# A decoder layer on one core: the calls of every engine written out one by one, five kinds of work moved between VectorE and GpSimd, and bias rows made in four passes

## The chip, the cores and the metric

The kernel runs on one core of a Trainium2 chip. The metric is the device time of one execution in microseconds, from several runs of which the median is given. One execution was also profiled; all rows below are of that one. Engines are named as in the profile: PE (TensorE matmuls), PEld (its weight loads), DVE (VectorE), ACT (ScalarE), POOL (GpSimd), SP (SyncE, which here only issues DMAs).

## What is computed

One decoder layer over 16 sequences of 128 tokens and 256 channels, in float32, layer norm after each of three blocks:

```python
q, k, v = x @ Wq.T + bq, x @ Wk.T + bk, x @ Wv.T + bv      # 16 query heads, 4 key heads, 16 wide
q, k = rope(rms_norm(q)) * gain, rope(rms_norm(k))
a = softmax(causal(q @ k.T / 4)) @ v @ Wo.T + bo
x1 = layernorm(x + a)
# a scan over the 128 tokens, per channel, keys from x1 and values from the context
x2 = layernorm(x1 + wkv(decay, first, k=x1, v=ctx))
h = relu(x2 @ sign(up).T * up_scale)
out = layernorm(x2 + (h @ sign(down).T * down_scale) * out_scale)
```

## The kernel before

The 16 sequences are taken as eight pairs p = 0 to 7 (`T` = 2 sequences at a time), and each pair passes through a chain of calls, each a small Python function that waits on semaphores and issues one to sixteen instructions. In order of the chain, with the engine and line where a step below needs it:

- `project` (PE, L305 and L311): q, k and v into PSUM, the bias added by a matmul of ones with `bias_rows`, three rows that hold the bias as three bf16 parts. `split_biases` (DVE, L904 to L919) makes these rows once, in seven passes on three partitions.
- `take_heads`, `squares`, `take_values`, `first_guess` (ACT); `head_sums`, `rope_cosines`, `rope_sines` (DVE); `rope_sum` (POOL, L813, tile `rot`); `newton_rms` (POOL); `scale_heads` (DVE, L1013, tile `qn`); `high_heads` (ACT), `low_heads` and `swap_keys` (DVE, tile `stack`).
- `head_rows` (SP, L237): a transposing DMA from `stack` to `rows`.
- `scores`, four times (PE, L348 and L352), `exps` (ACT, L653), `products` and two sets of transposes (PE), `attend_norm` (DVE), `project_out` (PE), `residual` and `moments` 0 (DVE), `inverse_root` 0 (POOL), `normed` 0 (POOL, L845, tile `x1`).
- `x1_to_channels` (PE), `keys` (ACT), `keys_by_context` (POOL, L820, tile `ke`), `scan` (DVE, L1083, tile `state`), `mix` (DVE, L1093), `log_den` and `first_rec` (ACT), `den_by_rec` (POOL), `num_by_rec`, `refine`, `add_mixed` (DVE; L1147, L1103, L1110), `mixed_to_tokens` (PE), `moments` 1 (DVE), `inverse_root` 1 (POOL), `normed` 1 (DVE, L1075, from PSUM).
- `x2_to_channels` (PE), `high_x2` (ACT), `low_x2` (DVE); then for n = 0 to 3 `ffn_up` (PE, L500), `relu` and `high_bits` (ACT), `low_bits` (tile `hid_lo`: POOL L833 for n = 0, 2, 3, DVE L1125 for n = 1), `ffn_down` (PE, L521); `scale_out` and `add_out` (DVE, L1131 and L1139, the latter into the single tile `r3`), `moments` 2, `inverse_root` 2, `normed` 2 (POOL, L845, tile `outb`), `store` (SP, L258).

Every engine runs its own program in order, and each program is a loop of steps: step i holds a fixed list of calls for pairs at fixed distances (on DVE the rope of pair i-2, the attention of i-4, the scan of i-5, the output of i-8). The list is the same in all steps; calls of pairs that do not exist fall away at both ends. PSUM has eight banks; several uses share one, and a matmul that takes over a bank waits for the last reader of the use before it (`PJ`, `AC`, `WO`, ... at L167 to L171 say which bank is whose). SP too is a loop: in a step it stores, loads the context, transposes heads, loads x and loads xT, three pairs ahead.

```python
LO_POOL, LO_DVE = (0, 2, 3), (1,)
PJ, AC, WO, X1, ZT, X2, DN = 2, 2, 4, 0, 4, 1, 5
PV = (1, 5)
UP = (4, 3, 1, 2)
SC = 6
```

Of the kernel before, what the change touches and what calls it, by code (L numbers as in the profile page):

```python
# [27 lines left out]
VW = 32  # L28
HB = REP + 1
# [16 lines left out]
def build(nc, x, xT, ctxT, wqkv, biases, gains, wo, decay_in, first_in, up, down, up_s, down_s, out_s,  # L46
          rope_cos, rope_sin, ident_in, pick_in, out):
    with ExitStack() as ctx:  # L48
# [3 lines left out]
        def sem(name):  # L52
# [6 lines left out]
        bias_in = sb("bias_in", [3, E + D])  # L59
        bias_hi = sb("bias_hi", [3, E + D], BF16)  # L60
        bias_r1 = sb("bias_r1", [3, E + D])
        bias_mid = sb("bias_mid", [3, E + D], BF16)
        bias_r2 = sb("bias_r2", [3, E + D])
        bias_a = sb("bias_a", [3, E + D])
        bias_b = sb("bias_b", [3, E + D])
        bias_rows = sb("bias_rows", [3, E + D], BF16)
        pick = sb("pick", [3, 3])
        ones_b = sb("ones_b", [3, 128], BF16)
# [95 lines left out]
            x2hi_done=1, x2lo_done=1, hid_done=8, hidhi_done=4, hidlo_done=3, lodve_done=1,  # L164
            o3_done=1, r3_done=1, bn3=2, ag3=2, ve3=1, rs3=1, out_done=2)

        LO_POOL, LO_DVE = (0, 2, 3), (1,)  # L167
# [12 lines left out]
        ones_ready = sem("ones_ready")  # L180
        pads_ready = sem("pads_ready")
# [32 lines left out]
        MIXER_SET = 9  # L214

# [3 lines left out]
        def _(sp):  # L219
            sp.dma_start(xT_sb[:, 0], xT[0]).then_inc(moved["xT_in"][0], 16)  # L220
            sp.dma_start(wqkv_sb[:], wqkv).then_inc(project_in, 16)
            sp.dma_start(bias_in[:], biases.partition_broadcast(3)).then_inc(bias_in_done, 16)
            sp.dma_start(pick[:], pick_in).then_inc(bias_in_done, 16)
# [40 lines left out]
            def step(i):  # L264

                if active(i - 7):
                    store(i - 7)
                if 2 <= i - 1 < PAIRS:
                    next_ctx(i - 1)
                if active(i):  # L270
                    head_rows(i)
                if 2 <= i < PAIRS:
                    next_x(i)
                if 2 <= i + 3 < PAIRS:
                    next_xT(i + 3)

            for i in range(-1, 15):
                step(i)
# [4 lines left out]
        def _(pe):  # L283
            guard_flag = []

            def project(p):
# [4 lines left out]
                if active(p - 6):  # L291
                    done(pe, "hid_done", p - 6, 8)
                elif active(p - 3):
                    done(pe, "attT_out", p - 3)
                elif active(p - 1):
                    done(pe, "qk_out", p - 1)
                    done(pe, "v_out", p - 1)
                if active(p - 6):
                    done(pe, "hid_done", p - 6, 4)
                elif active(p - 1):  # L300
                    done(pe, "qk_out", p - 1)
                    done(pe, "v_out", p - 1)
# [4 lines left out]
                if p == 0:  # L307
                    pe.wait_ge(bias_ready, 7)
                    pe.wait_ge(ones_ready, 3)
# [4 lines left out]
            def row_scores(p):  # L314

                landed(pe, "rows_in", p)
                freed(pe, "probs_done", p)
                q = rows[:, p % 2]
                for n in range(T * KVH):
# [4 lines left out]
                    nc.tensor.matmul(banks[:, SC], id_b[:], maskq_sb[:].rearrange("p j s -> p (j s)"),  # L324
                                     start=True, stop=False)
                    for j in range(REP):
                        for m, kb in enumerate((HB * t + REP, T * HB + t)):
                            mm = nc.tensor.matmul(banks[:, SC, j * S:(j + 1) * S], q[r:r + VW, HB * t + j, :],
                                                  q[r:r + VW, kb, :], start=False, stop=(j == REP - 1 and m == 1))
                    mm.then_inc(sems["rows_mm"], 1)  # L330
                done(pe, "rows_max", p)
                nc.tensor.transpose(banks[0:T * H, SC + 1, 0:S], row_max[:].rearrange("p n j -> p (n j)"), id_f[:])\
# [3 lines left out]
            def scores(p, m, guarded):  # L336
# [3 lines left out]
                if m == 0:  # L340
                    landed(pe, "rows_in", p)
                    freed(pe, "probs_done", p)
                else:
                    done(pe, "probs_done", p, m)
                for k, kb in enumerate((HB * t + REP, T * HB + t)):
                    for s in range(2):
                        r = VW * (2 * b + s)
                        nc.tensor.matmul(banks[:, SC + s], q[r:r + VW, kb, :],  # L348
                                         q[r:r + VW, HB * t:HB * t + REP, :].rearrange("p j s -> p (j s)"),
                                         start=(k == 0), stop=False)  # L350
                for s in range(2):
                    mm = nc.tensor.matmul(banks[:, SC + s], id_b[:], mask_sb[:].rearrange("p j s -> p (j s)"),  # L352
                                          start=False, stop=not guarded)
                    if guarded:
                        for j in range(REP):
                            h = (2 * m + s) * REP + j
                            mm = nc.tensor.matmul(banks[:, SC + s, j * S:(j + 1) * S],
                                                  id_f[:, h:h + 1].to_broadcast([128, S]), shift[:],
                                                  start=False, stop=(j == REP - 1))
                    mm.then_inc(sems["scores_mm"], 1)  # L360

            def products(p, t):
# [4 lines left out]
                if t == 0:  # L367
                    if active(p - 3):
                        done(pe, "x2lo_done", p - 3)
                    elif active(p - 4):  # L370
                        done(pe, "hid_done", p - 4, 6)
# [154 lines left out]
            def body(i, guarded):  # L526
# [42 lines left out]
                if active(i):  # L569
                    project(i)  # L570
# [696 lines left out]
```

## Time and profile before

| what | value |
|---|---|
| median of 3 runs (lowest to highest) | 253.75 us (253.46 to 255.29) |
| the profiled execution: its time, its span | 255.29 us, 253.5 us |
| mean granted TensorE clock | 0.894 |
| busy in the span: PE, DVE, ACT, POOL | 191.3, 171.3, 135.7, 160.5 us |
| HBM traffic | 9.29 MB read, 2.10 MB written |

The span runs from the first to the last instruction; 1.8 us of the execution lie around it. Busy times of an engine are those in which at least one of its instructions runs. An idle stretch is put down to the instruction that released the engine.

### The profile page before, as it was taken

Reading aid. Unit: us, or ns where it says so; the run is one execution under the profiler, and the core shown is the slowest. Engines: PE = TensorE matmul, PEld = TensorE weight load, DVE = VectorE, ACT = ScalarE, POOL = GpSimd, SP = SyncE. Lnnn points to the kernel's source line nnn. Section 1 sums busy time; section 2 is a strip of 40 time slices with the busy share of each in tenths; the row PEclk is TensorE's granted clock in tenths of the full one; section 3 lists DMA queues with packets and bytes.
Section 4 is the critical chain, followed back from the end, with each engine's and each line's share of the span. In section 5 each row is a group of like instructions: output and inputs, shape, how many; then the busy total and the mean of one; then the engine's idle time right before and its main releaser. Section 6 shows DMA issues by size and latency. Waiting matters only on the chain. (4 is left out here: it accounts for less than half of the span.)

```text
span 253.5 us, 3738 instructions
## 1 busy us (share of the span) xinstructions
PE 191.3 (75%) x1161; PEld 113.8 (45%) x1176; DVE 171.3 (68%) x325; ACT 135.7 (54%) x246; POOL 160.5 (63%) x195
## 2 busy tenths in 40 slices
PE   2554698998797899599989784999949761969360
PEld 1231143535244366355645551567537650657340
DVE  2966206678968957976898689368838829944540
ACT  2232527985654879157937681479536452365500
POOL 7642204093693698388649984774892897495855
PEclk9957569999979999799999997699997998699975
DMA  4795031421701801130140114011010000010111
GB/s 113 185 421 150 0 69 41 70 86 44 134 13 45 134 14 41 33 76 3 43 85 27 41 41 87 23 42 43 5 41 3 0 6 35 3 41 0 41 41 43
DMA packets 19212, 14.98 MB, mean 59 GB/s; under 512 B 14313, under 2 KB 14569, under 8 KB 18924
## 3 DMA queue, kind: packets, MB, share of 16 engines
q1 hardware_dynamic: 19180, 14.53, 21.5%
q8 instruction: 22, 0.36, 0.6%
q14 instruction: 10, 0.08, 0.1%
HBM read 9.29 MB, written 2.10 MB: 45 GB/s over the span
## 5 line engine op out<-in xcount | busy, mean ns | idle before, releaser
L833 POOL TENSOR_TENSOR hid_lo<-hid,hid_hi 128x512 f16<-128x512 f32 x24 | 33.6, 1404 | 20.1 <-ACT hid_hi L714 20.0
L521 PE MATMUL banks<-dn_sb,hid_hi 128*128 128x256 bf16 x128 | 34.2, 301 | 13.3 <-DVE hid_lo L1125 13.0
L653 ACT ACTIVATE probs<-banks 128x1024 f32<-128x1024 f32 x32 | 32.7, 1023 | 19.8 <-PE banks L352 19.8
L305 PE MATMUL banks<-wqkv_sb,xT_sb 128*128 128x384 f32 x64 | 29.0, 610 | 9.0 <-DMA wqkv_sb<-wqkv_dram 4.6
L521 PE MATMUL banks<-dn_sb,hid_lo 128*128 128x256 bf16 x128 | 34.1, 300 | 0.0
L707 ACT ACTIVATE hid<-banks,ups_man 128x256 f32<-128x256 f32 x64 | 26.9, 474 | 12.7 <-PE banks L500 12.4
L500 PE MATMUL banks<-x2hi,up_sb 128*128 128x256 f16 x128 | 31.8, 287 | 0.0
L500 PE MATMUL banks<-x2lo,up_sb 128*128 128x256 f16 x128 | 31.7, 286 | 0.0
L348 PE MATMUL banks<-rows 32*128 32x512 f16 x128 | 21.0, 409 | 13.5 <-DMA rows<-stack 6.0
L827 POOL TENSOR_TENSOR newt<-ratio,rec 128x512 f32<-128x512 f32 x8 | 10.2, 1269 | 26.9 <-ACT rec L692 26.9
L845 POOL TENSOR_SCALAR x<-r,mv,rstd 128x256 f32<-128x256 f32 x16 | 24.1, 1513 | 0.8 <-POOL rstd L787 0.8
L305 PEld LDWEIGHTS banks<-wqkv_sb,xT_sb 128*128 128x128 f32 x64 | 15.6, 250 | 19.7 <-issue 15.7
L813 POOL TENSOR_TENSOR rot<-rope_a,rope_b 128x640 f32<-128x640 f32 x8 | 12.3, 1540 | 18.4 <-DVE rope_a L993 18.4
L787 POOL TENSOR_TENSOR rstd<-veps,half_neg 128x2 f32<-128x2 f32 x24 | 22.4, 932 | 2.0
L521 PEld LDWEIGHTS banks<-dn_sb,hid_hi 128*128 128x128 f16 x128 | 13.9, 108 | 18.7 <-DVE hid_lo L1125 15.0
L1083 DVE TENSOR_TENSOR_SCAN state<-dec_sb,ke 128x1032 f32<-128x1032 f32 x8 | 20.3, 2539 | 0.3
L714 ACT ACTIVATE hid_hi<-hid 128x512 f16<-128x512 f32 x32 | 20.2, 632 | 0.5
L845 POOL TENSOR_SCALAR outb<-r,mv,rstd 128x256 f32<-128x256 f32 x16 | 19.5, 1225 | 0.4 <-POOL rstd L787 0.4
L352 PE MATMUL banks<-mask_sb,id_b 128*128 128x512 bf16 x49 | 17.5, 417 | 2.6 <-issue 2.6
L1139 DVE TENSOR_TENSOR r<-o,x 128x512 f32<-128x512 f32 x8 | 7.7, 962 | 16.4 <-POOL outb L845 16.3
L381 PE MATMUL banks<-probs,v_sb 128*32 128x512 f32 x128 | 18.4, 626 | 0.0
L613 ACT ACTIVATE qk<-banks 128x640 f32<-128x640 f32 x8 | 5.6, 702 | 20.6 <-PE banks L311 20.6
(107 smaller groups left out, 394.0 us busy)
## 6 DMA issues: line engine op xcount, KB each, us to landing
xT_sb<-xT_dram SPq DMA_DIRECT2D x8, 256.0 KB, 3.3
x_sb<-x_dram SPq DMA_DIRECT2D x8, 256.0 KB, 4.4
ctxT_sb<-ctxT_dram SPq DMA_DIRECT2D x8, 256.0 KB, 2.7
out_dram<-outb SPq DMA_DIRECT2D x8, 256.0 KB, 2.0
up_f<-up_dram SPq DMA_DIRECT2D x1, 1024.0 KB, 7.6
dn_f<-down_dram SPq DMA_DIRECT2D x1, 1024.0 KB, 9.6
wqkv_sb<-wqkv_dram SPq DMA_DIRECT2D x1, 384.0 KB, 3.3
wo_sb<-wo_dram SPq DMA_DIRECT2D x1, 256.0 KB, 3.8
```

Of the source, the lines that this page charges most:

```text
L305: nc.tensor.matmul(banks[:, PJ + t, 0:E], xT_sb[:, p % 2, c, t, :], wqkv_sb[:, c, :], start=(c == 0), stop=False)
L348: nc.tensor.matmul(banks[:, SC + s], q[r:r + VW, kb, :], q[r:r + VW, HB * t:HB * t + REP, :].rearrange("p j s -> p (j s)"), start=(k == 0) ...
L381: nc.tensor.matmul(banks[r:r + VW, PV[t], :], v_sb[:, p % 2, t, g, :], probs[:, KVH * t + g].rearrange("p j s -> p (j s)"), start=True, st ...
L500: mm = nc.tensor.matmul(banks[:, UP[n], s * T * S:(s + 1) * T * S], up_sb[:, c, j * 128:(j + 1) * 128], part[:, c, :, :].rearrange("p t s ...
L521: mm = nc.tensor.matmul(banks[:, DN, t * D:(t + 1) * D], part[:, j, t * S:(t + 1) * S], dn_sb[:, j, :], start=(j == 0 and t == 0 and m == ...
L653: nc.scalar.activation(probs[:, 2 * m:2 * m + 2].rearrange("p n j s -> p n (j s)"), banks[:, SC:SC + 2], ACT.Exp).then_inc(sems["probs_don ...
L707: nc.scalar.activation(hid[:, j, :], banks[:, UP[n], (j % 2) * T * S:(j % 2 + 1) * T * S], ACT.Relu, scale=ups_man[:, j:j + 1]).then_inc(s ...
L714: nc.scalar.activation(hid_hi[:, 2 * n:2 * n + 2], hid[:, 2 * n:2 * n + 2], ACT.Copy)\
L787: nc.gpsimd.tensor_tensor(rstd[n][:], veps[n][:], half_neg[:], ALU.pow)\
L833: nc.gpsimd.tensor_tensor(hid_lo[:, 2 * n:2 * n + 2], hid[:, 2 * n:2 * n + 2], hid_hi[:, 2 * n:2 * n + 2], ALU.subtract).then_inc(sems["hi ...
L845: nc.gpsimd.tensor_scalar(to[:, t], rows_of[:, t, :], mv[n][:, t, 0:1], rstd[n][:, t:t + 1], ALU.subtract, ALU.mult).then_inc(sems[name], 1)
L1083: nc.vector.tensor_tensor_scan(state[:, 1:2 * W + 1], dec_sb[:].rearrange("p c a t s -> p (c a t s)"), ke[:].rearrange("p c a t s -> p (c ...
```

## The change

1. **Written-out programs.** The loops of SP, PE, ACT, POOL and DVE are replaced by lists of calls, one line for each call and pair, with orders of their own. PE's part has eight blocks, `from_scores_0` to `from_scores_7`, each once for a guarded and once for an unguarded softmax; before, each loop step had these two forms.
2. **Banks.** The uses are dealt to the PSUM banks anew, and the waits for a bank stand as single lines in front of the call.
3. **Engines.** `rope_sum`, `keys_by_context`, `normed` 0 and `normed` 2 go from POOL to DVE, with the instructions unchanged in shape. `low_bits` 1 goes from DVE to POOL, and `low_bits` 2 from POOL to DVE. Each n of `low_bits` has a semaphore of its own, and `relu` n waits for `low_bits` n of the pair before only, not for all four.
4. **Bias rows.** The bias is broadcast to 97 partitions, and four passes leave its three bf16 parts on partitions 0, 64 and 96 (0 to 63 hold the first part, 64 to 95 the second); `ones_b` is zero but for these three rows. The 3x3 tile `pick` and its DMA are gone.

```diff
-        PJ, AC, WO, X1, ZT, X2, DN = 2, 2, 4, 0, 4, 1, 5
-        PV = (1, 5)
-        UP = (4, 3, 1, 2)
-        SC = 6
+        PJ, AC, WO, X1, ZT, X2, DN = 1, 3, 3, 4, 5, 5, 1
+        PV = (0, 3)
+        UP = (5, 2, 0, 2)
+        SC = (6, 6, 6, 6)
...
+            next_xT(2)
+            next_xT(3)
+            next_xT(4)
+            head_rows(0)
+            head_rows(1)
+            next_xT(5)
+            head_rows(2)
...
+            project(0)
+            pe.wait_ge(sems["qk_out"], 1)
+            pe.wait_ge(sems["v_out"], 1)
+            project(1)
+            pe.wait_ge(sems["qk_out"], 2)
+            pe.wait_ge(sems["v_out"], 2)
+            project(2)
...
-                freed(act, "hidlo_done", p)
-                freed(act, "lodve_done", p)
+                freed(act, f"lo{n}_done", p)
...
+            take_heads(0)
+            squares(0)
+            take_values(0)
+            first_guess(0)
+            take_heads(1)
+            take_values(1)
+            high_heads(0)
...
-                nc.vector.tensor_copy(bias_hi[:], bias_in[:]).then_inc(bias_ready, 1)
+                nc.vector.tensor_copy(bias_rows[:], bias_in[:]).then_inc(bias_ready, 1)
                 dve.wait_ge(bias_ready, 1)
-                nc.vector.tensor_tensor(bias_r1[:], bias_in[:], bias_hi[:], ALU.subtract).then_inc(bias_ready, 1)
+                nc.vector.tensor_tensor(bias_rest[:], bias_in[:], bias_rows[:], ALU.subtract).then_inc(bias_ready, 1)
                 dve.wait_ge(bias_ready, 2)
-                nc.vector.tensor_copy(bias_mid[:], bias_r1[:]).then_inc(bias_ready, 1)
+                nc.vector.tensor_copy(bias_rows[64:BR], bias_rest[64:BR]).then_inc(bias_ready, 1)
                 dve.wait_ge(bias_ready, 3)
...
+                nc.vector.tensor_tensor(bias_rows[96:BR], bias_rest[96:BR], bias_rows[96:BR], ALU.subtract)\
                     .then_inc(bias_ready, 1)
```

DVE's list from the scan of pair 0 to that of pair 1, and its end:

```diff
+            scan(0)
+            low_heads(3)
+            mix(0)
+            swap_keys(3)
+            rope_sines(4)
+            rope_cosines(4)
+            residual(1)
...
+            moments(0, 1, r1)
+            num_by_rec(0)
+            head_sums(4)
+            refine(0)
+            add_mixed(0)
+            normed(0, 1, r1, x1, "x1_done")
+            attend_norm(2, 0)
+            attend_norm(2, 1)
+            rope_sum(4)
+            keys_by_context(1)
+            scale_heads(4)
+            scan(1)
...
+            low_bits(6, 2)
+            low_x2(7)
+            moments(2, 5, r3)
+            normed(2, 5, r3, outb[:, 1], "out_done")
+            scale_out(6)
+            add_out(6)
+            moments(2, 6, r3)
+            low_bits(7, 2)
+            normed(2, 6, r3, outb[:, 0], "out_done")
+            scale_out(7)
+            add_out(7)
+            moments(2, 7, r3)
+            normed(2, 7, r3, outb[:, 1], "out_done")
```

PE's list at the end of the last block:

```diff
+                pe.wait_ge(sems["x2lo_done"], 8)
+                ffn_up(7, 0)
+                pe.wait_ge(sems["hid_done"], 56)
+                ffn_up(7, 1)
+                ffn_down(6, 3)
+                pe.wait_ge(sems["hid_done"], 54)
+                ffn_up(7, 2)
+                pe.wait_ge(sems["hid_done"], 60)
+                ffn_up(7, 3)
+                pe.wait_ge(sems["o3_done"], 7)
+                ffn_down(7, 0)
+                ffn_down(7, 1)
+                ffn_down(7, 2)
+                ffn_down(7, 3)
```

## Rows read from the trace of the kernel before

**Rows 1.** Stretches: busy time of each engine, granted clock (PEclk), DMA.

```profile
core 0: us, PE busy (x) PEld busy (x) DVE busy (x) ACT busy (x) POOL busy (x), PEclk, DMA share, GB/s
0.00:59.70 59.70, 41.09 (x171) 17.03 (x175) 32.87 (x71) 29.39 (x47) 26.24 (x52) 0.83 0.42 120
59.70:210.60 150.90, 126.94 (x827) 78.90 (x837) 114.96 (x216) 92.06 (x170) 106.96 (x117) 0.94 0.19 45
210.60:253.50 42.90, 23.28 (x164) 17.86 (x164) 23.45 (x39) 14.28 (x29) 27.30 (x27) 0.81 0.07 25
```

**Rows 2.** Waits, whole span: who waited for whom, total us, times, longest.

```profile
DVE r L1139 <- POOL outb L845: 16.3, 6, 4.1
PE banks L521 <- DVE hid_lo L1125: 13.0, 5, 4.1
DVE qn L1013 <- POOL rscale L866: 12.1, 8, 5.3
```

**Rows 3.** POOL by line, 59.7 to 210.6: count | busy us, mean ns | idle before.

```profile
L833 POOL TENSOR_TENSOR hid_lo<-hid,hid_hi 128x512 f16<-128x512 f32 x17 | 24.0, 1416 | 15.5 <-ACT hid_hi L714 15.5
L845 POOL TENSOR_SCALAR x<-r,mv,rstd 128x256 f32<-128x256 f32 x14 | 20.7, 1483 | 0.6 <-POOL rstd L787 0.6
L845 POOL TENSOR_SCALAR outb<-r,mv,rstd 128x256 f32<-128x256 f32 x8 | 9.7, 1225 | 0.0
L820 POOL TENSOR_TENSOR ke<-ke,ctxT_sb 128x512 f32<-128x512 f32 x7 | 7.6, 1092 | 0.0
L813 POOL TENSOR_TENSOR rot<-rope_a,rope_b 128x640 f32<-128x640 f32 x4 | 6.2, 1540 | 0.0
```

**Rows 4.** DVE by line and shape, whole span, same columns.

```profile
L1075 DVE TENSOR_SCALAR x<-banks,mv,rstd 128x256 f32<-128x256 f32 x16 | 7.9, 537 | 4.8 <-POOL rstd L787 4.8
L1147 DVE TENSOR_TENSOR guess<-ratio,rec 128x512 f32<-128x512 f32 x8 | 7.6, 951 | 0.0
L1013 DVE TENSOR_TENSOR qn<-rot,rscale 128x640 f32<-128x640 f32 x8 | 7.5, 934 | 12.1 <-POOL rscale L866 12.1
L945 DVE TENSOR_SCALAR dsc_b<-dsc_b,osc_b 128x256 f32<-128x256 f32 x1 | 0.4, 374 | 0.0
```

**Rows 5.** Single lines: the hid_lo subtraction on both engines, ns min/median/max.

```profile
L1125 DVE TENSOR_TENSOR hid_lo<-hid,hid_hi x8: 664/1144/1641, 103.4 to 238.5; 128x512 f16<-128x512 f32 x8
L833 POOL TENSOR_TENSOR hid_lo<-hid,hid_hi x24: 1152/1162/2537, 91.3 to 238.1; 128x512 f16<-128x512 f32 x24
```

**Rows 6.** Timeline of the start: start us, us, engine, line, what.

```profile
10.63 0.49 PE L311 MATMUL banks<-bias_rows,ones_b 3*128 3x384 bf16 x2 [1.15 <-DVE bias_rows L919]
15.56 4.53 PE L305 MATMUL banks<-wqkv_sb,xT_sb 128*128 128x384 f32 x8 [4.43 <-ACT v_sb L622]
17.30 0.82 DVE L1013 TENSOR_TENSOR qn<-rot,rscale 128x640 f32<-128x640 f32 x1 [0.98 <-POOL rscale L866]
20.10 1.50 SPq L237 DMA_TRANSPOSE rows<-stack  x1
23.90 1.03 PE L348 MATMUL banks<-rows 32*128 32x512 f16 x4 [3.39 <-DMA rows<-stack]
31.92 4.81 PE L305 MATMUL banks<-wqkv_sb,xT_sb 128*128 128x384 f32 x8
...
48.02 2.74 PE L305 MATMUL banks<-wqkv_sb,xT_sb 128*128 128x384 f32 x8
```

**Rows 7.** Timeline of the end, same columns.

```profile
210.63 3.25 DVE L1083 TENSOR_TENSOR_SCAN state<-dec_sb,ke 128x1032 f32<-128x1032 f32 x1
240.22 0.28 PE L521 MATMUL banks<-dn_sb,hid_hi 128*128 128x256 bf16 x1 [3.73 <-DVE hid_lo L1125]
244.72 0.69 DVE L1131 TENSOR_TENSOR o<-banks,dsc_b 128x512 f32<-128x512 f32 x1 [3.61 <-PE banks L521]
248.56 2.43 POOL L845 TENSOR_SCALAR outb<-r,mv,rstd 128x256 f32<-128x256 f32 x2 [0.20 <-POOL rstd L787]
```

More of the change, by code:

```diff
@@ L28 @@
 VW = 32
+BR = 97
 HB = REP + 1
@@ new lines, in _ @@
+            normed(0, 2, r1, x1, "x1_done")
+            add_mixed(1)
+            attend_norm(3, 0)
+            attend_norm(3, 1)
+            rope_cosines(5)
+            keys_by_context(2)
+            rope_sum(5)
+            scale_heads(5)
+            scan(2)
+            low_heads(5)
+            moments(1, 1, z)
+            mix(2)
+            residual(3)
+            swap_keys(5)
+            moments(0, 3, r1)
+            low_bits(0, 2)
+            num_by_rec(2)
+            normed(1, 1, z, x2[:, 1], "x2_done")
@@ new lines, in _ @@
+            with dve.If(guard_flag[0]):
+                row_maxima(5)
+            rope_cosines(6)
+            refine(2)
+            head_sums(6)
+            low_x2(1)
+            rope_sines(6)
+            attend_norm(4, 0)
+            add_mixed(2)
+            normed(0, 3, r1, x1, "x1_done")
+            attend_norm(4, 1)
+            rope_sum(6)
+            keys_by_context(3)
+            scale_heads(6)
+            scan(3)
+            low_heads(6)
+            mix(3)
+            moments(1, 2, z)
@@ new lines, in _ @@
+            residual(4)
+            scale_out(0)
+            add_out(0)
+            normed(1, 2, z, x2[:, 0], "x2_done")
+            swap_keys(6)
+            with dve.If(guard_flag[0]):
+                row_maxima(6)
+            num_by_rec(3)
+            moments(2, 0, r3)
+            low_x2(2)
+            refine(3)
+            moments(0, 4, r1)
+            add_mixed(3)
+            rope_cosines(7)
+            head_sums(7)
+            low_bits(1, 2)
+            normed(0, 4, r1, x1, "x1_done")
@@ new lines, in _ @@
+            attend_norm(5, 0)
+            attend_norm(5, 1)
+            normed(2, 0, r3, outb[:, 0], "out_done")
+            rope_sines(7)
+            keys_by_context(4)
+            rope_sum(7)
+            scan(4)
+            scale_heads(7)
+            mix(4)
+            low_heads(7)
+            scale_out(1)
+            moments(1, 3, z)
+            swap_keys(7)
+            add_out(1)
+            moments(2, 1, r3)
+            residual(5)
+            normed(1, 3, z, x2[:, 1], "x2_done")
@@ new lines, in _ @@
+            with dve.If(guard_flag[0]):
+                row_maxima(7)
+            moments(0, 5, r1)
+            num_by_rec(4)
+            low_x2(3)
+            refine(4)
+            add_mixed(4)
+            attend_norm(6, 0)
+            normed(0, 5, r1, x1, "x1_done")
+            low_bits(2, 2)
+            attend_norm(6, 1)
+            keys_by_context(5)
+            scan(5)
+            normed(2, 1, r3, outb[:, 1], "out_done")
+            mix(5)
+            moments(1, 4, z)
+            scale_out(2)
@@ new lines, in _ @@
+            add_out(2)
+            num_by_rec(5)
+            residual(6)
+            normed(1, 4, z, x2[:, 0], "x2_done")
+            moments(0, 6, r1)
+            refine(5)
+            moments(2, 2, r3)
+            add_mixed(5)
+            attend_norm(7, 0)
+            normed(0, 6, r1, x1, "x1_done")
+            low_x2(4)
+            attend_norm(7, 1)
+            low_bits(3, 2)
+            keys_by_context(6)
+            normed(2, 2, r3, outb[:, 0], "out_done")
+            scan(6)
@@ new lines, in _ @@
+            moments(1, 5, z)
+            mix(6)
+            scale_out(3)
+            add_out(3)
+            residual(7)
+            normed(1, 5, z, x2[:, 1], "x2_done")
+            moments(0, 7, r1)
+            num_by_rec(6)
+            moments(2, 3, r3)
+            refine(6)
+            add_mixed(6)
+            normed(0, 7, r1, x1, "x1_done")
+            low_x2(5)
+            low_bits(4, 2)
+            keys_by_context(7)
+            normed(2, 3, r3, outb[:, 1], "out_done")
+            scan(7)
```

1132 lines of the change are left out of this document (766 added, 366 removed).

## The prediction, made before the changed kernel ran

> **What bounds the kernel now.** I read the stretches first, then the waits, then the two engines that exchange work, then the start and the end of the timeline. I cut the span where the scan of a pair starts on DVE (L1083), because this call stands in the middle of a pair's chain: A runs from 0 to the scan of pair 0 at 59.7, B from there to the scan of pair 7 at 210.6, C from there to the end [rows 1]. The reader should see that no engine is full anywhere. In B, the long middle of 150.9 us, PE is busy for 126.94, POOL for 106.96, DVE for 114.96, ACT for 92.06 [rows 1]: 84, 71, 76 and 61 per cent. So B is not bound by one engine's work but by calls that stand behind others in a queue. The waits say which: DVE's `add_out` waits 16.3 us for POOL's `outb` (the single tile `r3` is not free before `normed` 2 of the last pair is done), PE waits 13.0 us for the one `hid_lo` that DVE makes, because that call stands behind the scan or behind `add_out`, and DVE waits 12.1 us for `rscale`, which POOL makes after `rope_sum` [rows 2]. All three are orders or POOL's slowness, not bandwidth: the DMA share in B is 0.19 [rows 1].
>
> **Stretch B, part by part.** Four kinds of calls come to DVE. Going by the new list between its scan(0) and its scan(7), these are `rope_sum` for pairs 4 to 7, `keys_by_context` for 1 to 7, `normed` 0 for 1 to 7 and `normed` 2 for 0 to 3. The prices are the nearest DVE rows. `rope_sum` has the shape and the two SBUF inputs of L1013, 0.934 us [rows 4]: 4 x 0.934 = 3.7. `keys_by_context` has those of L1147, 0.951 [rows 4]: 7 x 0.951 = 6.7. `normed` is two 128x256 instructions a call, 11 x 2 = 22, and DVE never did them out of SBUF here; the same operation out of PSUM takes 0.537 (L1075), a one-scalar one between SBUF tiles 0.374 (L945) [rows 4]. I take 0.374, as source and result lie in SBUF: 22 x 0.374 = 8.2, with 11.8 as the other end. Together 3.7 + 6.7 + 8.2 = 18.6, and DVE's work in B becomes 114.96 + 18.6 = 133.6 us. The exchange of `low_bits` 1 against 2 changes no count on either engine.
>
> POOL loses 20.7 + 9.7 + 7.6 + 6.2 = 44.2 us in B [rows 3] and falls to about 63, which leaves it less than half busy: the wait for `rscale` loses its cause, and so does the one for `outb`. PE's work stays at 126.94: the matmuls are the same (97 rows in place of 3 change neither columns nor count), and the granted clock of 0.94 leaves little to win [rows 1]. So DVE becomes the fullest engine, PE stands right below it, and B can't be much under 127.
>
> How full does DVE get? I stepped the new list from scan(0) to scan(1). After `mix(0)` come `swap_keys`, two rope calls, `residual(1)` and `moments` before `num_by_rec(0)` asks for ACT's two short functions; `num_by_rec` and `head_sums(4)` cover POOL's `den_by_rec` before `refine(0)`; `normed` 0 comes four calls after its moments, `scale_heads(4)` six after `head_sums(4)`. I found no call there that would wait for something late, and none in the next two periods that I stepped more coarsely. So I give DVE 4.4 us of idle time in B: 133.6 + 4.4 = 138. The low end is 127 (PE alone), the high end 150.9 (no gain).
>
> **The lock between the two engines.** One thing can spoil this. The same `hid_lo` subtraction takes 0.664 to 1.641 us on DVE and 1.152 to 2.537 on POOL [rows 5]: when both work at once, each can hold the other for about a whole instruction. The 133.6 holds this delay at today's rate, since L1013 and L1147 are means. With 44.2 of POOL's 106.96 us gone I expect less of it, and book no gain for that. The Trainium skill ("SBUF — State Buffer", section "Who interferes with whom") states why: VectorE and GpSimd share one port pair under an exclusive lock, which a VectorE instruction takes when it has two SBUF inputs or is a `tensor_scalar` between SBUF tiles in a two-port mode. By that rule all four kinds that move to DVE become holders of the lock, which speaks against the change; the trace agrees that the delay exists, with 1.641 against 0.664 and 2.537 against 1.152.
>
> **Stretch A.** The bias chain no longer ends after `project(0)`: the bias matmul's wait of 1.15 us goes [rows 6], so `project(0)` ends near 10.0. On ACT `take_values(0)` now stands ahead of `first_guess(0)`, so `project(1)` can start about 1.8 us later, at 11.8, not at 15.56 [rows 6]. That wins little, because the first scores hang on `rows`: `scale_heads(0)` starts at 17.30, the transposing DMA at 20.10, the first scores at 23.90 [rows 6]. `scale_heads(0)` gets no earlier by more than some tenths, for `small_constants` now stands in front of it on DVE. And on SP `head_rows(0)` is put behind `next_xT(4)`, which waits for `project(2)`. A project takes 4.53 to 4.81 us at the low clock and 2.74 at the high one, plus 0.49 for the bias [rows 6]. With about 1.1 us between two of them (two ACT copies), `project(2)` ends at 11.8 + 5.0 + 1.1 + 5.0 = 22.9, or at 11.8 + 3.2 + 1.1 + 3.2 = 19.3. So `rows` comes 2.8 us later or not later at all. Against this, the project of 4.81 us that stood among the scores of pair 0 at 31.92 [rows 6] is out of the way. The bounds are -4.8 and +2.8; I take 0, A = 59.7. The shorter bias chain by itself is thus worth nothing: the rope chain of pair 0 covers it.
>
> **Stretch C.** After the scan of pair 7 comes its feed-forward part, then the output. Three items go. PE waits 3.73 us at 240.22 for a `hid_lo` on DVE, which stood behind `add_out`, which waited for `outb` [rows 7]; in the new list it is made by POOL, and DVE's own is queued behind calls that need no `outb`. The last `normed` takes 2.43 us on POOL [rows 7], on DVE 2 x 0.374 = 0.75: 1.7. The scan at 210.63 takes 3.25 us beside POOL's `hid_lo` [rows 7]; I take 1.0 less for it and its like. 42.9 - 3.7 - 1.7 - 1.0 = 36.5. The low end is 34 (the other `hid_lo` wait in C goes too), the high end 42.9.
>
> **The sum.** 59.7 + 138 + 36.5 = 234.2 us of span. The profiled execution took 255.29 with a span of 253.5, so 1.8 lies around it: 236.0. That execution lies 1.5 above the median of 253.75, so I predict 236.0 - 1.5 = 234.5, a ratio of 0.924.
>
> **Rivals.**
> 1. *B does not shrink* (247.4 = 59.7 + 150.9 + 36.5 + 0.3). Two in-order engines that are both nearly full stall each other. For: today's PE is 84 per cent busy in B and DVE 76. Against: the named waits of rows 2 lose their causes. Chance 0.18.
> 2. *The lock* (251). POOL's 24 `hid_lo` each take 2.537 instead of 1.162, as some do today [rows 5], and half of it reaches `ffn_down`: 24 x 1.375 x 0.5 = 16.5 on top of 234.5. This is what the skill's rule would do if DVE, now the fuller engine, always came first. Against: POOL has less than half the work, and DVE has fewer of its instructions to collide with. Chance 0.09.
> 3. *Slower* (271). DVE gets the moved 18.6 us but is no better filled than the 76 per cent of today: 133.6 / 0.76 = 175 in B. It decides from a fill below 85 per cent on (133.6 / 0.85 = 157, which eats C's gain). The place is PE's queue, where `x2_to_channels` and `products` wait for DVE's `normed` 1 and `residual`, and DVE in turn for PE's transposes. Chance 0.08.
> 4. *The start comes late* (237.3): `rows` of pair 0 waits for `project(2)` at the low clock, +2.8. Chance 0.10.
>
> **How the numbers follow.** The forecast has 0.55. It and rivals 1 and 4 hold 0.83; their ends are 224 (B at 127: 59.7 + 127 + 36.5 + 0.3 = 223.5) and 250 (rival 1 with 2.6 more for A or C). The likeliest case alone spans 224 to 243. One per cent of 253.75 is 2.5, about what runs of this kernel can tell apart. Faster by over 1% (under 251.2) are the forecast, rivals 1 and 4 and a quarter of rival 2: 0.85. Within 1%: the rest of rival 2, 0.07. Slower: rival 3, 0.08.
>
> **What would show it.** Right: scan(7) starts near 198, DVE is over 90 per cent busy between the two scans, POOL under 50; the waits DVE on `outb` and PE on DVE's `hid_lo` are gone; the last `normed` takes under 1 us on DVE. Wrong: DVE under 85 per cent in B with PE waiting for it; POOL's `hid_lo` at 2 us and more in the mean; `normed` on DVE over 0.54; the first scores after 27.

## The result and the profile after

The changed kernel takes 260.76 us (median of 12 runs, 256.37 to 264.28) against 253.13 for the kernel before (12 runs, 250.53 to 255.29): a ratio of 1.022 [1.017, 1.028]. Executions come in a faster and a slower state: the ratio is of the faster ones alone, for the changed kernel 5 of the 12 with a median of 258.57, which stands for it below, and its profiled execution is a slower one. The changed kernel is slower, though the interval leaves open whether by more than 2 per cent, and it was forecast 234.5 us, a ratio of 0.924. The profiled execution took 262.25 us, with a span of 260.4 and a mean granted clock of 0.866, where before it was 0.894.

The stretches, cut as in [rows 1] at the scans of pair 0 and pair 7 (columns: us, then busy us and count of PE, PEld, DVE, ACT, POOL, then granted clock, DMA share, GB/s):

```profile
0.00:76.80 76.80, 46.35 (x165) 18.77 (x170) 33.95 (x80) 28.09 (x45) 18.79 (x44) 0.76 0.33 97
76.80:222.50 145.70, 120.02 (x782) 74.40 (x790) 122.93 (x242) 88.31 (x163) 58.10 (x80) 0.93 0.18 44
222.50:260.40 37.90, 27.73 (x216) 22.27 (x216) 27.39 (x56) 18.56 (x39) 20.15 (x22) 0.86 0.09 35
```

Stretch A grew from 59.7 to 76.8, B shrank from 150.9 to 145.7, C from 42.9 to 37.9. So the end gained most of what was predicted, the middle less than half of it, and the start lost more than both gained. The span came out 26.2 us over the 234.2 that was worked out: 17.1 in A, 7.7 in B, 1.4 in C.

What the change meant to remove is gone, and other waits stand in its place. From the waits of the changed kernel:

```profile
POOL veps L1188 <- DVE mv L1480: 53.6, 15, 18.3
...
DVE prec L1452 <- PE banks L376: 21.0, 7, 8.9
...
PE banks L345 <- issue: 15.5, 6, 3.9
...
DVE bias_rows L1323 <- DMA bias_in<-biases_dram: 13.1, 1, 13.1
...
DVE ke L1565 <- issue: 8.8, 4, 4.4
```

Of the three waits of [rows 2] only 0.8 us of the one for `rscale` is left. POOL waits for DVE now, which costs nothing by itself, as POOL is 37 per cent busy. Two rows are new costs on the path: DVE waits 13.1 us for the bias to arrive, and PE stands still before `scores` (L345) in six places, for nothing that the profile can name. DVE in turn waits for PE's transposes (L376), and before `keys_by_context` (L1565) for nothing that has a name; between the two scans these two are 9.0 and 8.8 us.

**The start.** The timeline of the changed kernel, to be read against [rows 6]:

```profile
1.64 0.32 SPq L218 DMA_DIRECT2D bias_in<-biases_dram  x1
...
7.39 1.85 SPq L222 DMA_DIRECT2D xT_sb<-xT_dram  x1
...
14.75 0.49 DVE L1323 CAST bias_rows<-bias_in 97x640 bf16<-97x640 f32 x1 [13.09 <-DMA bias_in<-biases_dram]
...
18.18 0.82 PE L313 MATMUL banks<-bias_rows,ones_b 97*128 97x384 bf16 x2 [8.31 <-DVE bias_rows L1329]
...
27.88 2.82 PE L307 MATMUL banks<-wqkv_sb,xT_sb 128*128 128x384 f32 x8 [1.01 <-ACT qk L877]
30.54 0.49 PE L313 MATMUL banks<-bias_rows,ones_b 97*128 97x384 bf16 x2
31.43 1.63 SPq L232 DMA_TRANSPOSE rows<-stack  x1
35.50 1.03 PE L345 MATMUL banks<-rows 32*128 32x512 f16 x4 [4.47 <-DMA rows<-stack]
```

The bias is asked for at 1.64 and is there only at 14.7; in the trace its 97 packets of 2,560 bytes arrive one after another, one in about 0.10 us, the last at 14.2. The bias matmul starts at 18.18, where it was 10.63. The transposing DMA then goes out at 31.43, just after `project(2)` has ended: on SP it is queued behind `next_xT(4)`, which waits for that. The first scores start at 35.50 instead of 23.90.

**The blocks.** From PE's timeline, the start of four of the eight blocks `from_scores_0` to `from_scores_7`, and the one block that starts behind a `project`:

```profile
72.21 0.61 PE L345 MATMUL banks<-rows 32*128 32x512 f16 x4 [2.61 <-issue]
...
89.22 0.61 PE L345 MATMUL banks<-rows 32*128 32x512 f16 x4 [2.49 <-issue]
...
107.71 0.61 PE L345 MATMUL banks<-rows 32*128 32x512 f16 x4 [3.95 <-issue]
...
131.68 1.03 PE L345 MATMUL banks<-rows 32*128 32x512 f16 x4 [3.09 <-issue]
...
152.69 4.44 PE L307 MATMUL banks<-wqkv_sb,xT_sb 128*128 128x384 f32 x8
156.97 0.49 PE L313 MATMUL banks<-bias_rows,ones_b 97*128 97x384 bf16 x2
157.39 1.07 PE L368 MATMUL banks<-probs,v_sb 128*32 128x512 f32 x8
158.39 0.60 PE L345 MATMUL banks<-rows 32*128 32x512 f16 x4
```

With those at 51.82 (1.42) and 180.45 (1.96) the six stalls make the 15.5 us of the waits. One more of the kind, 2.10 us at 55.28 before transposes (L376), lies inside the second block, 3.5 us behind its start. Each block stands in an If/Else of its own, one form for the guarded softmax and one for the unguarded. The seventh, at 158.39, does not stall: when its branch is reached, PE still has `project(7)` and a group of `products` to do. In the kernel before, `project` stood at the end of each step's list, and PE has one such stall, right after a step that has no `project` any more:

```profile
156.93 1.03 PE L348 MATMUL banks<-rows 32*128 32x512 f16 x4 [2.81 <-issue]
```

### The profile page after: what moved, and what is told of

It is laid out like the page before. It is cut to its first block and busy times, and to the rows that moved or that the text cites. A ratio compares the mean times of both kernels' runs of the same rounds, so it can differ in the third digit from the quotient of the medians.

```text
span 260.4 us, 3757 instructions
## 1 busy us (share of the span) xinstructions
PE 194.1 (75%) x1162; PEld 115.4 (44%) x1176; DVE 184.3 (71%) x374; ACT 135.0 (52%) x246; POOL 97.0 (37%) x146
## 5 line engine op out<-in xcount | busy, mean ns | idle before, releaser
L1222 POOL TENSOR_TENSOR hid_lo<-hid,hid_hi 128x512 f16<-128x512 f32 x24 | 32.2, 1341 | 36.9 <-ACT hid_hi L977 36.9
L345 PE MATMUL banks<-rows 32*128 32x512 f16 x128 | 22.8, 438 | 23.9 <-issue 15.5
L307 PE MATMUL banks<-wqkv_sb,xT_sb 128*128 128x384 f32 x64 | 30.5, 635 | 7.2 <-DMA wqkv_sb<-wqkv_dram 4.4
L449 PE MATMUL banks<-dn_sb,hid_hi 128*128 128x256 bf16 x128 | 31.0, 282 | 1.5 <-DVE o L1548 0.8
L449 PE MATMUL banks<-dn_sb,hid_lo 128*128 128x256 bf16 x128 | 31.0, 282 | 0.0
L1188 POOL TENSOR_SCALAR veps<-mv 128x2 f32<-128x2 f32 x24 | 9.1, 379 | 54.5 <-DVE mv L1480 53.6
L350 PE MATMUL banks<-mask_sb,id_b 128*128 128x512 bf16 x50 | 18.7, 436 | 2.6 <-issue 2.6
L345 PEld LDWEIGHTS banks<-rows 32*128 32x128 f16 x128 | 3.9, 95 | 37.4 <-issue 24.1
L1191 POOL TENSOR_TENSOR rstd<-veps,half_neg 128x2 f32<-128x2 f32 x24 | 19.2, 799 | 2.1
L368 PE MATMUL banks<-probs,v_sb 128*32 128x512 f32 x128 | 18.6, 661 | 1.3 <-ACT probs L917 1.2
L1452 DVE RECIPROCAL prec<-banks 128x16 f32<-128x16 f32 x16 | 4.0, 251 | 21.0 <-PE banks L376 21.0
L436 PEld LDWEIGHTS banks<-x2hi,up_sb 128*128 128x128 f16 x128 | 13.5, 106 | 5.2 <-DVE x2lo L1534 1.6
```

The costliest lines, as they stand in the source:

```text
L307: nc.tensor.matmul(banks[:, PJ + t, 0:E], xT_sb[:, p % 2, c, t, :], wqkv_sb[:, c, :], start=(c == 0), stop=False)
L345: nc.tensor.matmul(banks[:, SC[m] + s], q[r:r + VW, kb, :], q[r:r + VW, HB * t:HB * t + REP, :].rearrange("p j s -> p (j s)"), start=(k == ...
L350: mm[s] = nc.tensor.matmul(banks[:, SC[m] + s], id_b[:], mask_sb[:].rearrange("p j s -> p (j s)"), start=False, stop=not guarded)
L368: nc.tensor.matmul(banks[r:r + VW, PV[t], :], v_sb[:, p % 2, t, g, :], probs[:, KVH * t + g].rearrange("p j s -> p (j s)"), start=True, st ...
L436: mm = nc.tensor.matmul(banks[:, UP[n], s * T * S:(s + 1) * T * S], up_sb[:, c, j * 128:(j + 1) * 128], part[:, c, :, :].rearrange("p t s ...
L449: mm = nc.tensor.matmul(banks[:, DN, t * D:(t + 1) * D], part[:, j, t * S:(t + 1) * S], dn_sb[:, j, :], start=(j == 0 and t == 0 and m == ...
```

## The experiments

Theory: the time is lost in two places, the bias transfer and SP's order at the start, and the branch at each block's start wherever PE has nothing queued. Rivals: PE and DVE stall each other as two nearly full engines do (rivals 1 and 3 of the prediction), or the new order is bad in itself.

**The bias part alone, both ways.** In the changed kernel, the old three rows with `pick` and seven passes:

```diff
-            sp.dma_start(bias_in[:], biases.partition_broadcast(BR)).then_inc(bias_in_done, 16)
+            sp.dma_start(bias_in[:], biases.partition_broadcast(3)).then_inc(bias_in_done, 16)
+            sp.dma_start(pick[:], pick_in).then_inc(bias_in_done, 16)
```

> The changed kernel with the bias part undone: three partitions, the pick tile and seven passes, as before. Theory (the bias arrives late): in the changed kernel the 97 packets of 2,560 bytes run one behind the other, 0.10 us each, and DVE's first bias pass starts at 14.75 us instead of 4.75; project(0) has to wait 8.3 us for it. Undone, the first scores start near 28 instead of 35.5 and the time falls by 7 to 8 us, to about 253. Rival (the start is late because of the orders, head_rows behind next_xT(4)): the bias matmul ends early, but the first scores move by less than 3 us and the time stays within 3 us of 260.

Measured: 254.81 us (253.57 to 256.31), 1.017 [1.001, 1.032] against before. The first scores start at 31.39, 4.1 us earlier, and the time is 3.8 below 258.57, half of the 7 to 8 expected. The result lies between the theory and the rival: the late bias is one cause of the late start and not the only one, as `project(2)` now waits 3.33 us for its `xT`.

In the kernel before, the new bias part alone, on 97 partitions:

> The kernel before with the bias part alone: 97 partitions and four passes. Theory (late bias): bias_rows are ready at 18 instead of 10.6, every later stage moves by about 7.5 us, time 260 to 261. Rival (the new orders made the start sensitive, the old ones absorb it): under 256.

Measured: 261.12 us (259.18 to 263.04), 1.045 [1.031, 1.060], 7.3 us over the 253.83 of the kernel before on that chip. Its timeline:

```profile
14.60 0.49 DVE L906 CAST bias_rows<-bias_in 97x640 bf16<-97x640 f32 x1 [12.94 <-DMA bias_in<-biases_dram]
...
18.03 0.82 PE L306 MATMUL banks<-bias_rows,ones_b 97*128 97x384 bf16 x2 [8.08 <-DVE bias_rows L912]
```

So this part of the change is a loss in the old order too, as large as the theory said.

**Why it arrives so late.** The same four passes, with the broadcast to 112 partitions, of which 97 are used; then to 113:

```diff
-        bias_in = sb("bias_in", [BR, E + D])
+        bias_in = sb("bias_in", [112, E + D])
...
-            sp.dma_start(bias_in[:], biases.partition_broadcast(BR)).then_inc(bias_in_done, 16)
+            sp.dma_start(bias_in[:], biases.partition_broadcast(112)).then_inc(bias_in_done, 16)
```

> The changed kernel with one size changed: the bias is broadcast to 112 partitions, not 97; the passes still work on 97. Theory (97 packets can't be dealt evenly to the 16 DMA engines and so go through one; 112 can): the first bias pass starts near 5 us, and the time falls by 8 to 10 us, to about 252. Rival (the amount of data takes the time, 0.10 us a packet whatever the count): 112 packets end 1.5 us later than 97, the first bias pass starts near 16, and the time rises by 1.5 us.

> The changed kernel with 113 partitions for the bias, a prime count like 97. Theory (an odd count leaves the packets in one row): packets of 2,560 bytes 0.10 us apart, the last near 4.3 + 113 x 0.10 = 15.7 us, DVE's first bias pass near 16. Rival (97 was unlucky for another reason, more partitions are fine): first pass near 6 as with 112.

Measured with 112: 256.55 us (253.73 to 261.32), 1.019 [0.997, 1.042]. The start of its timeline:

```profile
5.85 0.49 DVE L1323 CAST bias_rows<-bias_in 97x640 bf16<-97x640 f32 x1 [4.20 <-DMA bias_in<-biases_dram]
...
9.69 0.60 SPq L257 DMA_DIRECT2D dn_f<-down_dram  x1
...
11.04 16.59 SPq L238 DMA_DIRECT2D xT_sb<-xT_dram  x3
...
21.38 5.46 PE L307 MATMUL banks<-wqkv_sb,xT_sb 128*128 128x384 f32 x8 [6.09 <-DMA xT_sb<-xT_dram]
```

Measured with 113: 257.71 us (one run), and

```profile
16.29 0.49 DVE L1323 CAST bias_rows<-bias_in 97x640 bf16<-97x640 f32 x1 [14.63 <-DMA bias_in<-biases_dram]
```

More bytes arrive 9 us earlier when they go to 112 partitions, and one partition more puts them back: the number of partitions decides, not the size. The Trainium skill ("DMA: Bandwidth & Descriptors", section "Why a DMA increments its semaphore by 16 and not by 1") states that a DMA is split over the largest number of engines, up to 16, that divides the count of the slowest dimension: 16 for 112, and one for the primes 97 and 113. The trace agrees: from the first packet's start to the last one's end, 112 packets take from 3.8 to 5.5 us, 97 from 3.9 to 14.2, 113 from 4.0 to 15.7. An odd count that is no prime was not run, so that "odd" in the expectation is not shown.

The row at 21.38 shows what is late next. `xT` of pair 2 is issued on SP behind the two large feed-forward weights, `project(2)` waits 6.09 us for it, and the transposing DMA still waits for `project(2)`. So half of what the bias gave back is lost again: the bias matmul comes 8.3 us earlier (9.88), the first scores 4.2 (31.34). In the time little of it is left, some 2 us against 258.57, where the theory had 8 to 10.

**The branches.** First, no If/Else on PE at all, which leaves out the guarded softmax:

```diff
-            with pe.If(guard_flag[0]):
-                from_scores_0(True)
-            with pe.Else():
-                from_scores_0(False)
...
+            from_scores_0(False)
+            from_scores_1(False)
```

> The changed kernel without PE's choice between guarded and unguarded blocks: only the unguarded ones stand in its program, one behind the other (it leaves out the guarded softmax, which these inputs don't take). Theory (at six or seven of the eight block starts PE sits 1.4 to 4 us idle with no releaser, because nothing is queued behind the branch): these gaps go, and the time falls by 10 to 16 us, to 245 to 250. Rival (these gaps only hide waits for ACT and DVE that would come anyway): the gaps turn into waits with a name, and the time falls by less than 4 us.

Then one If/Else around all eight blocks, with nothing left out:

```diff
             with pe.If(guard_flag[0]):
-                from_scores_7(True)
+                all_blocks(True)
             with pe.Else():
-                from_scores_7(False)
+                all_blocks(False)
```

> The changed kernel with one choice between guarded and unguarded for all eight blocks together, nothing left out. Theory (each of the eight branches costs its own stall): one branch is left, in front of the first scores, where PE waits for rows anyway; the time is within 2 us of the run without branches, 231 to 235. Rival (the run without branches was faster because the guarded code was gone from the program): the time stays over 250.

Measured: without branches 232.84 us (230.01 to 233.32), 0.926 [0.911, 0.942]; with one branch 236.93 (236.33 to 237.06), the kernel before at 252.93 beside it. The first gained 25.7 us, where 10 to 16 had been expected; the second had been expected at 231 to 235 and came out 4.1 us above the first. Its first scores start 1.7 us later (36.10 and 34.37); why it is slower stays open. With nothing changed but the number of branches the kernel is 21.6 us faster than the changed one (258.57 - 236.93). The stretches of the kernel with one branch, cut at its own scans:

```profile
0.00:68.20 68.20, 41.99 (x166) 17.22 (x170) 33.93 (x80) 27.67 (x45) 18.79 (x44) 0.77 0.36 108
68.20:196.90 128.70, 114.66 (x781) 72.17 (x790) 122.79 (x241) 88.04 (x163) 57.62 (x80) 0.97 0.18 49
196.90:235.10 38.20, 27.91 (x216) 22.35 (x216) 27.46 (x56) 18.63 (x40) 20.14 (x22) 0.86 0.09 35
```

The two profiled spans differ by 25.3 us (260.4 - 235.1), of which some 4 belong to that one execution of the changed kernel, which took 262.25 and not 258.57. PE is busy 194.1 us in the one and 184.6 in the other, with the same matmuls but for a missing record or two: 9.5 us of the 25.3 are the same work taking longer, beside a granted clock of 0.93 against 0.97 in B. The other 15.8 are idle time of PE; the seven stalls are 17.6, and the waits for `rows`, the bias and the weights are together 1.7 longer with one branch, so this account closes. How much of the 9.5 us the stalls cause by themselves can't be told from one profiled execution of each.

For B the account is closer. DVE's busy time there is equal in both (122.93 and 122.79), so no work came or went; the 17.0 us between 145.7 and 128.7 are idle time of DVE, which falls from 22.8 to 5.9 us. Its 9.0 us of waits for PE's transposes are gone from B, and of the 8.8 before `keys_by_context` 1.5 are left. In B, DVE is 95 per cent busy now: that is rivals 1 and 3 gone.

The Trainium skill ("Runtime: NRT & Kernel Launch", section "Instruction fetch mechanics") states that a taken branch whose target is not in the window of instructions at hand makes the engine fetch that page by DMA before it can go on. The trace agrees as far as it reaches: the queue of instruction packets moves 23 packets of 16 KB in the changed kernel, 11 with one branch and 9 without, and in the changed kernel such packets begin 2.5 to 4.2 us before each of the stalled scores at 72.21 to 131.68 (at 69.7, 86.6, 103.5 and 129.0). The kernel before moves 22 of them with a single stall, so the fetch alone is not the loss.

**What covers a branch.** If it is queued work that hides a branch, the same order of calls with the blocks cut right behind `project(3)` to `project(7)` must lose most of its stalls:

```diff
-            def from_scores_0(guarded):
+            def part_0(guarded):
...
                 products(0, 1)
-
-            def from_scores_1(guarded):
-
                 pe.wait_ge(sems["probs_done"], 4)
...
                 project(3)
+
+            def part_1(guarded):
+
                 pe.wait_ge(sems["att_done"], 2)
```

> The changed kernel with the same order of all calls, but its blocks end elsewhere: right after project(3), (4), (5), (6) and (7), so six branches in place of eight, five of them with a project queued in front. Theory (a queued project hides the branch): no idle stretch of over 1 us at these five places, time 231 to 237. Rival (the number of branches decides, not what stands in front of them): six eighths of the loss stay, 253 to 256.

Measured: 240.66 us (239.26 to 241.72), 17.9 below the changed kernel (258.57), 3.7 above one branch, and 3.7 worse than the theory's upper end of 237. Three of the five places still stall by just over 1 us. In its timeline (with 1.04 at 139.17):

```profile
83.19 2.75 PE L307 MATMUL banks<-wqkv_sb,xT_sb 128*128 128x384 f32 x8
85.78 0.49 PE L313 MATMUL banks<-bias_rows,ones_b 97*128 97x384 bf16 x2
87.49 0.61 PE L345 MATMUL banks<-rows 32*128 32x512 f16 x4 [1.22 <-issue]
...
112.78 0.66 PE L376 MATMUL banks<-id_f,att_un 128*128 128x128 f32 x4 [1.19 <-issue]
```

Two more idle stretches, 0.74 at 90.67 and 1.13 at 142.44, lie some 3 us behind such a start, inside the block. A `project` at the high clock (2.75 us and 0.49 for the bias) is not quite enough to cover a branch. One of 4.44 with 0.49 and 1.07 behind it, in the changed kernel at 152.69, was. As an estimate from these rows, a branch takes a time that queued matmuls can cover: the matmuls that ran right before a stalled start, 0.6 to 2.8 us in the changed kernel and 3.1 to 3.2 here, and the stall behind them add up to 3.6 to 5.0 us each time. In the kernel before, 4.0 us of `ffn_down` and `project` (127.79 to 131.82) left no stall.

**The branches of the kernel before.** Its If/Else taken away, which again leaves out the guarded softmax:

> The kernel before without its branches on PE (nine loop steps with a guarded and an unguarded form; the guarded one is left out). Theory (each step ends with project, 2.7 to 4.8 us of queued matmuls under which the new code is fetched, so the branch costs nothing except in the steps from i = 8 on, which have no project; the page shows one idle stretch of 2.8 us there): the time falls by 2 to 6 us, to 248 to 252. Rival (a branch costs the same everywhere): nine branches fall away and the time drops by 25 us or more, as in the changed kernel, to below 230.

Measured: 253.06 us (252.66 to 253.57), beside 252.93 (248.34 to 256.00) for the kernel before: no gain that these runs can tell, where the theory expected 2 to 6 us. The kernel before has nine such branches, and they cost nothing that can be measured.

Then, to bring the stalls into the old order, `project` moved ahead of two calls that stood before it:

```diff
+                if active(i):
+                    project(i)
                 if active(i - 3):
                     project_out(i - 3)
                 if active(i - 6):
                     ffn_down(i - 6, 1)
-                if active(i):
-                    project(i)
```

once with the branches and once, as a control, without:

> The kernel before, its eight-fold step changed in one place: project stands in front of project_out and ffn_down 1 and no longer at the end of the step, so that each branch follows a matmul that waits for hid_lo. Theory (what stands queued in front of a branch decides its price): idle stretches of over 1 us without a releaser appear at step starts, and the time is 5 to 15 us over that of the same order without branches. Rival (the changed kernel's stalls come from its code's length or place): no such stretches, the two runs within 2 us of each other.

> The same order as the run with project early, without PE's branches (the guarded softmax is left out). It is the control: it shows what the move of project costs by itself. Theory and rival alike: between 248 and 260; the difference to the run with branches decides.

Measured: 258.53 us (257.25 to 264.57), 1.022 [1.018, 1.027], and 258.69 (256.67 to 260.80), 1.020 [1.013, 1.027]. The stalls came where the theory put them, at the block starts of the one with branches:

```profile
113.82 0.60 PE L348 MATMUL banks<-rows 32*128 32x512 f16 x4 [2.33 <-issue]
136.69 0.60 PE L348 MATMUL banks<-rows 32*128 32x512 f16 x4 [1.31 <-issue]
161.23 0.60 PE L348 MATMUL banks<-rows 32*128 32x512 f16 x4 [1.91 <-issue]
```

But the two are equally fast, where the theory expected 5 to 15 us between them. So its second half fails: a stall of PE is no loss as such. In the control, PE's longest waits are others:

```profile
PE banks L521 <- DVE hid_lo L1119: 9.4, 3, 4.1
PE banks L405 <- DVE att L1033: 8.2, 3, 3.6
PE banks L433 <- POOL x L839: 7.2, 4, 2.7
```

With the branches these three are 7.9, 7.0 and 6.1 us, 3.8 less together, against 5.6 us of stalls. That PE in the old order waits for DVE and POOL in any case, and that a stall there only takes the place of such a wait, fits these rows; it was not tested further.

**The start mended.** With one branch, first the bias on 112 partitions alone, then also SP's order: `xT` of pair 2 ahead of the large weights, and the heads of pair 0 ahead of `next_xT(3)`:

```diff
+            next_xT(2)
             sp.dma_start(up_f[:], up).then_inc(ffn_in, 16)
...
-            next_xT(2)
+            head_rows(0)
             next_xT(3)
             next_xT(4)
-            head_rows(0)
             head_rows(1)
```

> One branch and the bias on 112 partitions, SP's order as in the changed kernel. It splits the 14 us between the run with one branch (236.9) and the one with the bias and SP's order mended too (222.7). Theory (both count, since in the run with 112 partitions and eight branches the third project waited 6.1 us for xT(2), which was asked for behind the large weights): 230 to 233, so that SP's order is worth 8 to 10 us and the bias 4 to 6. Rival (SP's order is only covered time): within 2 us of 222.7.

> One branch, the bias broadcast to 112 partitions, and on SP xT(2) asked for ahead of the two large weights and head_rows(0) ahead of xT(3). Theory (the start then loses nothing of its 17 us): the first scores at 22 to 24 us, the scan of pair 0 near 57, time 222 to 226, faster than either kernel. Rival (the start is held by the slow clock and by ACT's order): first scores no earlier than 28, time 228 or more.

Measured: 231.52 us (228.06 to 232.15), 0.908 [0.898, 0.919], and 222.69 (219.73 to 223.98), the kernel before at 252.93 beside it. The last is the fastest kernel of this study. Its stretches and its start:

```profile
0.00:55.40 55.40, 40.36 (x166) 16.39 (x170) 32.94 (x80) 27.77 (x45) 17.55 (x44) 0.88 0.44 134
55.40:182.50 127.10, 112.99 (x781) 71.37 (x790) 122.87 (x242) 88.04 (x163) 57.54 (x80) 0.98 0.19 50
182.50:220.40 37.90, 27.73 (x216) 22.27 (x216) 27.39 (x56) 18.54 (x39) 20.11 (x22) 0.86 0.09 35
```

```profile
16.66 2.82 PE L307 MATMUL banks<-wqkv_sb,xT_sb 128*128 128x384 f32 x8 [1.01 <-ACT v_sb L864]
...
19.79 1.47 SPq L232 DMA_TRANSPOSE rows<-stack  x1
...
23.07 0.60 PE L345 MATMUL banks<-rows 32*128 32x512 f16 x4 [3.27 <-DMA rows<-stack]
```

`project(2)` waits for no transfer any more, and the first scores are at 23.07, a little earlier than before the change (23.90). Taken away one after another, the three causes are worth 21.6 us (258.57 to 236.93, branches), 5.4 (236.93 to 231.52, the bias transfer) and 8.8 (231.52 to 222.69, SP's order). The last two are medians of four runs each that lie up to 4 us apart, so each can be off by some 2 us; the kernel before lay between 252.93 and 253.53 on the chips of these runs. Without them the written-out orders and the work moved to DVE leave a kernel that is some 30 us faster than before (252.93 and 222.69).

## Why the prediction was wrong

**Stretch A: the failed step.** "The shorter bias chain by itself is thus worth nothing" counted passes on DVE and left the transfer out. Item 4 of the change says that the bias goes to 97 partitions instead of 3, and no price was set on that. The transfer took 13.1 us, and the bias matmul's wait grew from 1.15 to 8.31 instead of going away. Mended, it is worth 5.4 us.

**Stretch A: SP's order was seen and mis-sized.** The prediction named the heads of pair 0 behind `next_xT(4)` and `project(2)`, with 2.8 us at most, and took 0. But it let `project(2)` start as soon as PE was free. With the bias early, `project(2)` waits 6.09 us for its `xT`, which is behind two large weights on SP; the prediction counted what stands ahead of `head_rows(0)` and not what stands ahead of `next_xT(2)`. In the profiled time to scan(0), the three causes are 8.6 us (76.8 to 68.2, branches), 2.9 (to 65.3, bias) and 9.9 (to 55.4, SP). What is left, 55.4, lies 4.3 below the 59.7 of before and 0.5 above the low bound of -4.8. Rival 4 had the right place with a price that was too small. And the side on which the time fell was held by rival 3 alone, for a mechanism that did not occur: its sign came, with DVE 84 per cent busy in B, but with one branch in place of eight the same orders fill DVE to 95.

**Stretch B: the failed step.** "I found no call there that would wait for something late" looked at semaphores only. Part 1 of the change moved the blocks' ends away from `project`, and the branch at each start was not priced, though the waits of before held one such stall of 2.8 us at a start with no `project` ahead of it. With one branch B is 17.0 us shorter (145.7 against 128.7), and the whole kernel 21.6; this step is the largest part of the miss.

**Stretch B: what held.** The waits on `outb` and DVE's `hid_lo` went, and that on `rscale` but for 0.8 us. The prediction put all of them on B, though its rows were of the whole span; in B they were 10.1, 5.2 and 5.1 us. With the branches out of the way B takes 127.1 to 128.7 us, against 138 predicted with a low end of 127. The 10 us of difference are DVE's work: 133.6 predicted, 122.8 measured. The moved calls were priced about right. From DVE's lines in the changed kernel, whole span, to be read against [rows 4, 5]:

```profile
L1492 DVE TENSOR_SCALAR outb<-r,mv,rstd 128x256 f32<-128x256 f32 x16 | 8.2, 554 | 3.2 <-POOL rstd L1191 3.2
...
L1492 DVE TENSOR_SCALAR x<-r,mv,rstd 128x256 f32<-128x256 f32 x16 | 7.5, 510 | 0.0
...
L1423 DVE TENSOR_TENSOR rot<-rope_a,rope_b 128x640 f32<-128x640 f32 x8 | 6.6, 820 | 0.2
...
L1542 DVE TENSOR_TENSOR hid_lo<-hid,hid_hi 128x512 f16<-128x512 f32 x8 | 5.7, 707 | 0.6 <-ACT hid_hi L977 0.6
L1565 DVE TENSOR_TENSOR ke<-ke,ctxT_sb 128x512 f32<-128x512 f32 x8 | 5.5, 694 | 10.4 <-issue 8.8 <-ACT ke L942 1.5
```

`rope_sum` was priced at 0.934 and took 0.820, `keys_by_context` 0.951 and 0.694, `normed` 0.374 and 0.51 to 0.55 in the mean (the median of both forms is about 0.41). One of them is thus just over the 0.54 that the prediction set as a sign of being wrong. In B itself the moved calls take 3.3 + 4.9 + 10.5 = 18.7 us, for 18.6; the errors cancel, which is luck. What was mis-sized is the work that stayed. Eight instructions of it, some 3.9 us at the prices of before, lie before the scan of pair 7 in the old order and behind it in the new one. In B the `stack` subtraction fell from 6.7 to 4.0 us and that of `hid_lo` on DVE from 5.3 to 3.6. The rest of the 10.8 us stays open.

**The lock.** Rival 2 did not come: it had 2.537 us for each `hid_lo` on POOL, and in the changed kernel they take 1.341 in the mean, where all 24 took 1.404 before:

```profile
L1222 POOL TENSOR_TENSOR hid_lo<-hid,hid_hi 128x512 f16<-128x512 f32 x24 | 32.2, 1341 | 36.9 <-ACT hid_hi L977 36.9
```

The Trainium skill ("SBUF — State Buffer", section "Who interferes with whom") states that of VectorE and GpSimd the one that issues first has the port pair they share for its whole instruction, and blocks the other. The trace agrees in the longest cases: `normed` on DVE takes 1.25 us against a median of 0.41, and POOL's longest `hid_lo` went up from 2.537 to 2.849. In sum, DVE's `hid_lo` fell from 1.150 to 0.707 with POOL's work in B down from 106.96 to 58.10 us. That fewer instructions meet then fits this, but is not shown, and not every line gained: POOL's `den_by_rec` rose from 1.269 to 1.386 in the mean, DVE's `scale_heads` from 0.934 to 1.052.

**Stretch C.** 37.9 against 36.5. The 3.73 us wait for `hid_lo` is gone, the last `normed` takes 0.74 us on DVE (0.75 predicted), the scan of pair 7 takes 2.30, 0.95 less (1.0 predicted). What it did not count are the eight DVE instructions, some 3.9 us, that now fall behind that scan; whether they are the 1.4 us is not shown.

## What to carry to other kernels

When a program with branches is reordered, look at what stands behind each branch and what is queued ahead of it: with 6 us of PE work ahead it was hidden here, with 3.2 us just over 1 us stayed, with 0.6 to 2.8 us it cost 1.4 to 4 us each time, and one branch around everything took that away. For a DMA price the number of partitions as well as the bytes; from 97 to 112 the bias arrived 9 us earlier. And when the start is re-ordered, follow a transfer's queue in both directions: what it delays, and what it is behind.

## What the hardware showed that was not expected

- A broadcast of 2,560 bytes to each of 97 or 113 partitions arrived one packet in 0.10 us (13 to 15 us in all, from issue); to 112, all were there 4.2 us after the issue. SP's own issues slowed down with it: `xT` of pair 1 took 1.85 us to issue, at 7.39, where with 112 partitions it is 0.43 at 4.47.
- An If/Else on PE behind 0.6 to 2.8 us of matmuls stalled PE for 1.42 to 3.95 us; behind 3.1 to 3.2 us, 1.04 to 1.22 were left; behind 6.0, nothing.
- Seven stalls of PE, 17.6 us, went with seven of eight branches, and with them 21.6 us of time; between the two profiled executions the same matmuls also took 9.5 us less, at a granted clock of 0.97 in place of 0.93 in B.
- The same kind of stall, 5.6 us of it in three places, cost the old order nothing that can be measured (258.53 against 258.69), where PE waits for other engines anyway.
